# Query bias by a matmul of the identity instead of an 8-byte-piece load, and GpSimd's low expert weights in two instructions each

## The chip, the cores and the metric

The program runs on all 8 cores of one Trainium2 chip. Each core handles 4 of the 32 sequences, 256 tokens, with all the weights, and no core talks to another. The metric is device time in microseconds of the slowest core, median of the runs. Engines: PE is TensorE, PEld its weight load, DVE VectorE, ACT ScalarE, POOL GpSimd, SP SyncE; `SPq` and `ACTq` rows are DMA issues from those engines' queues.

## The reference, cut to what matters

A two-layer decoder, post-norm, fp32: linear attention with biases, cross attention, a block of self attention and a mixture of 8 experts, grouped self attention, latent cross attention, a ternary-weight feed-forward. The change touches two places.

```
q = heads(x @ q_w.T + q_b);  k = heads(x @ k_w.T + k_b);  v = heads(x @ v_w.T + v_b)
qp, kp = elu(q) + 1, elu(k) + 1
attn = qp @ (kp.T @ v) / (qp . sum(kp) + eps)            # linear attention, first sublayer
...
hg, hu = Wg[e] @ x, Wu[e] @ x                             # for each of the 8 experts
y = Wd[e] @ (silu(hg) * hu);  out = sum over e of cw[e] * y
```

## The kernel before, in words

A core's 256 tokens are two tiles (pairs of sequences) of 128 tokens. Every engine has its own instruction stream, written out by hand in program order; they meet in semaphores. There is no planner.

**Start of the program.** `SP` issues all large loads in one order: the transposed input `XT` (`ld.xt0`), key and value weights (`early0`), small tables, the context, query weights (`early_q`), the tables with the identity (`ld.tables`), `X`, and so on; three further pieces of constants (`small[:, S_COLS:S_LATE]`, 9 columns per partition, 36 bytes) stand tenth. `ACT` issues two loads from its own queue: one row of 1088 constants (key, value and output bias, norm weights) into partition 0, line 2299, and, line 2300, the query bias, which lies in memory as 128 pairs of 4-byte numbers and is read as 128 pieces of 8 bytes into one partition of `stat`. Both add to `ld.rows`, and PE waits for both (32) before its first bias matmul.

**Linear attention on PE** (`lin_pe`). A bias is put into PSUM by a matmul with one partition (a row of ones times the bias row), and the projection accumulates on it. The order is: 4 warm-up matmuls of ones (line 379), wait for `ld.rows`, key and value bias of both tiles (389, 393), the norm weights spread over the partitions (402), query bias of both tiles (398, 4 matmuls), wait for `XT` and `early0`, key and value projection of both tiles (407), wait for `early_q`, query projection (415) and the key-value sums (431). An fp32 matmul shows as two records. DVE follows with `low` (549) and `elu` (555) for keys and queries, ACT with the exponential (506).

**The experts** (`moe_pe`, lines 1553 and 1570). Each fp32 weight is a high and a low part (fp32r), and each product three matmuls. Expert e+1's weights are split while PE computes expert e. Each expert has 3072 columns in three pieces of 1024. ACT copies the high parts (1668), and the low parts are a subtraction of two SBUF tiles (1673, `split_low`). While expert e is in work, DVE does piece 1 of expert e+1, and POOL does piece 2 of expert e and piece 0 of expert e+1 back to back. PE starts the gate and up matmuls of expert e+1 when `moe.w_low` (DVE's piece) and `moe.w_low_pool` (POOL's) are there. In between DVE makes silu times up (1627, one input in PSUM) and the low part of the hidden activations (1630, both inputs in SBUF), in the order 1627 of m, then 1630 of m-1; DVE's 1673 stands after 1630 of m = 1. ACT makes silu (1603) and high parts (1608), and after the last m of experts 2 and 3 it also converts feed-forward weights (line 2033).

Of the kernel before, what the change touches and what calls it, by code (L numbers as in the profile page):

```python
# [139 lines left out]
def decoder(nc, dram, out):  # L140

    with ExitStack() as ctx:
# [61 lines left out]
        ld = sems("ld", "rows x0 xt0 early0 early_q ctx tables causal small early l1a latent_q latent_kq latent_o latent_s ffn expert0 expert1")  # L204
# [152 lines left out]
        q_row = stat[0:1, :].rearrange("o (t m) -> o m t", m=2)  # L357
# [23 lines left out]
        def lin_pe():  # L381
# [13 lines left out]
            def query_bias(u):  # L395

                for m in range(2):
                    pe.matmul(ps[:, query_halves[u], m * P:(m + 1) * P], q_row[:, m], one_row, start=m == 0, stop=False, skip_group_check=True)
# [68 lines left out]
            pe.wait_ge(ld.rows.sem, 32)  # L467
# [4 lines left out]
            for u in range(PAIRS):  # L472
                query_bias(u)
            pe.wait_ge(ld.xt0.sem, 16)
            pe.wait_ge(ld.early0.sem, 16)
            for u in range(PAIRS):
                project(u, key_halves[u], 0, s.k_psum)
                project(u, 2 + u, D, s.v_psum)
            pe.wait_ge(ld.early_q.sem, 16)
# [5 lines left out]
            pe.wait_ge(ld.tables.sem, 16)  # L485
# [11 lines left out]
        def lin_act():  # L497
# [33 lines left out]
            act.wait_ge(ld.small.sem, 32)  # L531
# [817 lines left out]
        def soft_pool(L):  # L1349
# [13 lines left out]
            def load(i, k):  # L1363
# [4 lines left out]
                if L.bias_x:  # L1368
                    pool.wait_ge(ld.l1a.sem, 112)
                    pool.wait_ge(ld.small.sem, 32)  # L1370
                    pool.tensor_tensor(X[:, p, :], X[:, p, :], SM.l1_ob, ALU.add).then_inc(s.xb.sem, 1)
# [471 lines left out]
        def rotate_kv_dve():  # L1843
# [4 lines left out]
            dve.wait_ge(ld.small.sem, 32)  # L1848
# [357 lines left out]
        def _(sp):  # L2206
# [4 lines left out]
            sp.dma_start(ctx_tok[:, :, :], dram["ctx"].rearrange("(t p) c -> p t c", p=P)).then_inc(ld.ctx.sem, 16)  # L2211
            sp.dma_start(big[:, 0:512], dram["early"][:, 0:512]).then_inc(ld.early_q.sem, 16)
# [3 lines left out]
            sp.dma_start(small[:, S_COLS:S_LATE], dram["small"][:, S_COLS:S_LATE]).then_inc(ld.small.sem, 16)  # L2216
# [199 lines left out]
```

## Time and profile before

| | us |
|---|---|
| median of 3 runs (282.39 to 282.84) | 282.8 |
| profiled execution, its own time | 282.63 |
| span of its slowest core, core 0 | 280.8 |
| spans of all cores | 279.1 to 280.8 |
| PE busy, share of the span | 250.8, 89% |
| DVE busy | 188.0, 67% |
| POOL busy | 109.7, 39% |

The span runs from a core's first to its last instruction; the own time of the execution is 1.83 us more. Times of rows are microseconds from the start of the span, on core 0. A row of the timeline merges neighbouring instructions of one line (`x8`), so it shows the start of the first and the time to the end of the last; merged rows overlap a little.

### The profile page before, as it was taken

Reading aid. Unit: us, or ns where it says so; the run is one execution under the profiler, and the core shown is the slowest. Engines: PE = TensorE matmul, PEld = TensorE weight load, DVE = VectorE, ACT = ScalarE, POOL = GpSimd, SP = SyncE. Lnnn points to the kernel's source line nnn. Section 1 sums busy time; section 2 is a strip of 40 time slices with the busy share of each in tenths; the row PEclk is TensorE's granted clock in tenths of the full one; section 3 lists DMA queues with packets and bytes.
Section 4 is the critical chain, followed back from the end, with each engine's and each line's share of the span. In section 5 each row is a group of like instructions: output and inputs, shape, how many; then the busy total and the mean of one; then the engine's idle time right before and its main releaser. Section 6 shows DMA issues by size and latency. Waiting matters only on the chain.

```text
span 280.8 us, 5184 instructions; the slowest of 8 cores (279.1 to 280.8 us)
## 1 busy us (share of the span) xinstructions
PE 250.8 (89%) x2037; PEld 206.8 (74%) x2037; DVE 188.0 (67%) x384; ACT 132.4 (47%) x276; POOL 109.7 (39%) x105
## 2 busy tenths in 40 slices
PE   2899979789799999888989998899999999988792
PEld 2686437567499998788989587658849999867472
DVE  0117775696547988798786376996626889595855
ACT  1022253487567467845742177574614333355250
POOL 2253200189416747347531233002935876020201
PEclk9999999999999999999999999999999999999888
DMA  6999920006600051562990693000000000000001
GB/s 124 276 333 320 322 87 2 0 4 221 224 7 2 0 224 32 196 224 88 292 339 33 195 327 152 4 2 0 2 0 0 2 0 2 4 0 2 1 0 37
DMA packets 5018, 28.66 MB, mean 102 GB/s; under 512 B 1153, under 2 KB 2177, under 8 KB 3202
## 3 DMA queue, kind: packets, MB, share of 16 engines
q1 hardware_dynamic: 4848, 28.33, 31.0%
q8 instruction: 16, 0.26, 0.4%
q14 instruction: 8, 0.07, 0.1%
q10 hardware_dynamic: 146, 0.01, 0.0%
HBM read 28.07 MB, written 0.26 MB: 101 GB/s over the span
## 4 chain that ended last, share of the span: by engine, by line
PE 37%; DVE 23%; issue 6%; ACT 5%; POOL 1%; POOLq 0%; DVEq 0%; ACTq 0%
PE ps L1553 10%; DVE big_r L1630 5%; DVE work L1945 3%; PE ps L1570 3%; PE ps L791 3%; PE ps L1783 3%; PE ps L1789 2%; PE ps L1892 2%; PE ps L971 2%; PE ps L1913 2%; DVE work L1627 2%; PE ps L1795 1%; DVE mid_r L1673 1%; DVE work_r L1933 1%; PE ps L821 1%
## 5 line engine op out<-in xcount | busy, mean ns | idle before, releaser
L1553 PE MATMUL ps<-big_r,mid_r 128*128 128x256 f32 x384 | 48.9, 286 | 4.8 <-DVE mid_r L1673 3.6
L1553 PEld LDWEIGHTS ps<-big_r,mid_r 128*128 128x128 f32 x384 | 46.6, 191 | 7.0 <-DVE mid_r L1673 4.7
L1673 POOL TENSOR_TENSOR mid_r<-big,mid_r 128x1024 fp32r<-128x1024 f32 x17 | 41.2, 2445 | 6.7 <-ACT mid_r L1668 6.7
L1630 DVE TENSOR_TENSOR big_r<-work,big_r 128x256 fp32r<-128x256 f32 x32 | 35.1, 1098 | 0.9 <-ACT big_r L1608 0.6
L241 POOL TENSOR_TENSOR stat<-stat,tables 128x2 f32<-128x2 f32 (+1 forms) x10 | 7.0, 697 | 70.0 <-DVE stat L234 38.5
L791 PE MATMUL ps<-causal,ident_bf 128*128 128x512 bf16 x117 | 29.4, 383 | 0.6 <-DVE X L1656 0.6
L1668 ACT ACTIVATE mid_r<-big 128x1024 fp32r<-128x1024 f32 x24 | 25.0, 1052 | 0.7 <-DMA big<-in_experts 0.7
L1570 PE MATMUL ps<-mid_r,big_r 128*128 128x256 f32 x192 | 24.2, 283 | 0.0
L1570 PEld LDWEIGHTS ps<-mid_r,big_r 128*128 128x128 f32 x192 | 23.6, 192 | 0.0
L1961 POOL TENSOR_TENSOR work<-work 128x512 f32<-128x512 f32 x12 | 19.3, 1606 | 8.0 <-DVE work L1945 7.8
L1627 DVE TENSOR_TENSOR work<-work,ps 128x256 f32<-128x256 f32 x32 | 13.4, 418 | 12.8 <-ACT work L1603 9.2
L1608 ACT ACTIVATE big_r<-work 128x256 fp32r<-128x256 f32 x32 | 13.3, 416 | 17.0 <-DVE work L1627 16.9
L791 PEld LDWEIGHTS ps<-causal,ident_bf 128*128 128x128 bf16 x117 | 11.2, 100 | 10.9 <-DVE X L1656 0.8
L1945 DVE TENSOR_TENSOR work<-ps,tables 128x512 f32<-128x512 f32 x24 | 15.5, 686 | 5.4 <-PE ps L1892 4.4
L1603 ACT ACTIVATE work<-ps 128x256 f32<-128x256 f32 x32 | 12.2, 380 | 10.4 <-PE ps L1553 10.0
L1892 PE MATMUL ps<-x_high,mid_r 128*128 128x256 f32 x96 | 15.8, 282 | 0.2 <-DVE XT_r L326 0.2
L898 PEld LDWEIGHTS ps<-tables,work 128*128 128x128 f32 x80 | 8.9, 141 | 7.1 <-issue 3.1
L898 PE MATMUL ps<-tables,work 128*128 128x128 f32 x80 | 11.2, 278 | 3.1 <-ACT work L1065 1.5
L1892 PEld LDWEIGHTS ps<-x_high,mid_r 128*128 128x128 f32 x96 | 13.3, 189 | 0.7 <-issue 0.7
L1833 DVE TENSOR_TENSOR mid_r<-ps,mid_r 128x384 fp32r<-128x384 f32 x16 | 8.6, 555 | 7.2 <-ACT mid_r L1819 6.4
L1230 DVE TENSOR_REDUCE scores_max<-ps 128x16 f32<-128x1024 f32 x8 | 9.8, 1222 | 2.4 <-PE ps L876 2.0
L1783 PE MATMUL ps<-big 128*128 128x192 f32 x64 | 11.0, 328 | 0.0
(248 smaller groups left out, 493.7 us busy)
## 6 DMA issues: line engine op xcount, KB each, us to landing
big<-in_experts SPq DMA_DIRECT2D x8, 1536.0 KB, 7.6
big<-in_latent SPq DMA_DIRECT2D x2, 2048.0 KB, 16.4
big<-in_latent SPq DMA_DIRECT2D x1, 2560.0 KB, 12.6
big<-in_ffn SPq DMA_DIRECT2D x1, 2048.0 KB, 26.0
big<-in_latent SPq DMA_DIRECT2D x1, 1536.0 KB, 11.3
big<-in_early SPq DMA_DIRECT2D x1, 1288.0 KB, 10.8
big<-in_early SPq DMA_DIRECT2D x1, 512.0 KB, 6.6
big<-in_early SPq DMA_DIRECT2D x2, 256.0 KB, 8.3
```

Source lines behind the costliest of these rows:

```text
L791: nc.tensor.matmul(ps[:, bank, :], ident_bf[:, :], causal[:, :], start=True, stop=True)
L898: mm = pe.transpose(ps[:, 2 + half, n * P:(n + 1) * P], sd[:, us, (4 * half + n) * P:(4 * half + n + 1) * P], T.ident)
L1553: mm = pe.matmul(ps[:, 2 * n + m % 2, 0:GT], w[:, kc * I + m * P:kc * I + (m + 1) * P], x_parts[:, b, kc, c * GT:(c + 1) * GT], start=y + ...
L1570: mm = pe.matmul(ps[:, 4 + t, 0:D], hidden[:, us, a, m, t * P:(t + 1) * P], expert[slot][b].down[:, m * D:(m + 1) * D], start=m + y == 0, ...
L1627: dve.tensor_tensor(h_full[:, m % 2], silu[:, m % 2], ps[:, 2 + m % 2, 0:GT], ALU.mult).then_inc(moe.h.sem, 1)
L1630: dve.tensor_tensor(hidden[:, us, 1, m - 1], h_full[:, (m - 1) % 2], hidden[:, us, 0, m - 1].bitcast(F32), ALU.subtract).then_inc(moe.h_lo ...
L1668: nc.scalar.activation(piece_of(w_parts[e % 2][:, 0], n), piece_of(raw[e % 2], n), ACT.Copy).then_inc(moe.w_high.sem, 1)
L1673: eng.tensor_tensor(piece_of(w_parts[e % 2][:, 1], n), piece_of(raw[e % 2], n), piece_of(w_parts[e % 2][:, 0], n).bitcast(F32), ALU.subtra ...
L1783: mm = pe.matmul(bank[:, kc * QC:(kc + 1) * QC], lw.wq[:, at0 * D + kc * P:at0 * D + (kc + 1) * P], lw.wkcq[:, at0 * QC:(at0 + 1) * QC], s ...
L1892: mm = pe.matmul(ps[:, 2 * t + x, 0:GT], fold_q[:, a, kc, at0:at0 + P], (x_high, XT_r)[b][:, kc, bass.ds(i * GT, GT)], start=y + kc == 0, ...
L1945: ins = dve.tensor_tensor(turned[:, t, 2 * n:2 * n + 2].rearrange("p x (b s) -> p x b s", s=S), halves_in, table, ALU.mult)
L1961: pool.tensor_tensor(turned[:, b, 0::2], turned[:, b, 0::2], turned[:, b, 1::2], ALU.add).then_inc(qry.add.sem, 1)
```

## The change

The query bias now comes from `SM.l0_qb`, two columns of the 9-column block in all partitions: a matmul with the identity as the weights and these two columns, each repeated 128 times, as the moving tile, one matmul per tile of tokens. Its place on PE is behind the key and value projections. The 9-column load has a semaphore of its own, `cols`, and moves from tenth to fifth place on SP's queue. ACT's second load is gone. POOL's low parts (those that count in `moe.w_low_pool`) are made in two instructions of 512 columns, with the count at the second one; a piece that counts in `moe.w_low` stays whole.

```
-            pe.wait_ge(ld.rows.sem, 32)
+            pe.wait_ge(ld.rows.sem, 16)
...
-                for m in range(2):
-                    pe.matmul(ps[:, query_halves[u], m * P:(m + 1) * P], q_row[:, m], one_row, start=m == 0, ...)
+                pe.matmul(ps[:, query_halves[u], 0:2 * P].rearrange("p (m t) -> p m t", m=2), T.ident,
+                          SM.l0_qb[:, :, None].broadcast_to([P, 2, P]), start=True, stop=False, ...)
...
-            for u in range(PAIRS):
-                query_bias(u)
             pe.wait_ge(ld.xt0.sem, 16)
             pe.wait_ge(ld.early0.sem, 16)
             for u in range(PAIRS):
                 project(u, key_halves[u], 0, s.k_psum)
                 project(u, 2 + u, D, s.v_psum)
+            pe.wait_ge(ld.cols.sem, 16)
+            pe.wait_ge(ld.tables.sem, 16)
+            query_bias(0)
+            query_bias(1)
             pe.wait_ge(ld.early_q.sem, 16)
...
-            eng.tensor_tensor(piece_of(w_parts[e % 2][:, 1], n), piece_of(raw[e % 2], n),
-                              piece_of(w_parts[e % 2][:, 0], n).bitcast(F32), ALU.subtract).then_inc(done.sem, 1)
+            shares = 2 if done is moe.w_low_pool else 1
+            for m in range(shares):
+                own = slice(m * WE // PIECES // shares, (m + 1) * WE // PIECES // shares)
+                ins = eng.tensor_tensor(low[:, own], full[:, own], high[:, own], ALU.subtract)
+            ins.then_inc(done.sem, 1)
...
-            act.dma_start(stat[0:1, :], dram["small"][:, S_COLS:S_COLS + 2]).then_inc(ld.rows.sem, 16)
```

The waits of ACT, POOL and DVE for the small constants are changed to the new counts (`ld.small` 16 in place of 32, and `ld.cols` 16).

## Rows read from the trace of the kernel before

**Rows 1.** The page's head, core 0.
```profile
span 280.8 us, 5184 instructions; the slowest of 8 cores (279.1 to 280.8 us)
```

**Rows 2.** Timeline, 0 to 24 us: start, us, engine, line, operation [idle before <-releaser].
```profile
0.74 0.51 ACTq L2299 DMA_DIRECT2D small<-in_small  x1
...
1.18 0.41 SPq L2209 DMA_DIRECT2D big<-in_early  x1
1.29 0.63 ACTq L2300 DMA_DIRECT2D stat<-in_small  x1
...
2.71 0.47 SPq L2212 DMA_DIRECT2D big<-in_early  x1
...
8.20 1.22 PE L389 MATMUL ps<-small,ones 1*128 1x256 f32 x2 [5.12 <-DMA stat<-in_small]
...
12.84 1.91 PE L398 MATMUL ps<-ones,stat 1*128 1x128 f32 x8
...
14.68 5.98 PE L407 MATMUL ps<-big,XT 128*128 128x256 f32 x16
...
20.50 1.05 PE L415 MATMUL ps<-XT,big 128*128 128x128 f32 x8
```

**Rows 3.** DMA issues by line: size and median us from issue to landing.
```profile
big<-in_early SPq DMA_DIRECT2D x1, 512.0 KB, 6.6
big<-in_early SPq DMA_DIRECT2D x2, 256.0 KB, 8.3
...
XT<-in_x_t SPq DMA_DIRECT2D x1, 256.0 KB, 3.0
...
small<-in_small SPq DMA_DIRECT2D x1, 4.5 KB, 5.2
```

**Rows 4.** Line 407 in 14.5 to 18, then 19.8 to 22.5 us: min/median/max ns, starts.
```profile
L407 PE MATMUL ps<-big,XT x8: 634/634/795, 14.7 to 17.8; 128*128 128x256 f32 x8
...
L407 PE MATMUL ps<-big,XT x4: 379/379/379, 19.6 to 20.3; 128*128 128x256 f32 x4
```

**Rows 5.** Windows: us, busy and instructions of PE, PEld, DVE, ACT, POOL, granted clock, DMA share, GB/s.
```profile
14.00:16.00 2.00, 2.00 (x7) 1.60 (x7) 0.00 (x0) 0.00 (x0) 1.78 (x6) 1.00 0.99 315
```

**Rows 6.** Waits, 76 to 156 us: us in total, times, longest.
```profile
PE ps L1553 <- DVE mid_r L1673: 3.6, 5, 1.0
```

**Rows 7.** Timeline of POOL and DVE, 126 to 134 us.
```profile
126.90 4.96 POOL L1673 TENSOR_TENSOR mid_r<-big,mid_r 128x1024 fp32r<-128x1024 f32 x2 [0.99 <-ACT mid_r L1668]
...
127.62 1.97 DVE L1630 TENSOR_TENSOR big_r<-work,big_r 128x256 fp32r<-128x256 f32 x1
...
130.03 2.11 DVE L1630 TENSOR_TENSOR big_r<-work,big_r 128x256 fp32r<-128x256 f32 x1
132.06 1.21 DVE L1673 TENSOR_TENSOR mid_r<-big,mid_r 128x1024 fp32r<-128x1024 f32 x1
```

**Rows 8.** Line 1630 by duration (min/median/max ns), and a POOL group of 512 columns.
```profile
L1630 DVE TENSOR_TENSOR big_r<-work,big_r x32: 410/426/2201, 82.5 to 150.8; 128x256 fp32r<-128x256 f32 x32
...
L1840 POOL TENSOR_TENSOR big_r<-big,big_r 128x512 fp32r<-128x512 f32 x8 | 9.9, 1275 | 2.2 <-ACT big_r L1815 2.2
```

**Rows 9.** Timeline of PE in the experts.
```profile
113.26 3.13 PE L1553 MATMUL ps<-big_r,mid_r 128*128 128x256 f32 x24 [0.96 <-DVE mid_r L1673]
...
123.68 6.02 PE L1553 MATMUL ps<-big_r,mid_r 128*128 128x256 f32 x48 [0.94 <-DVE mid_r L1673]
129.54 3.04 PE L1570 MATMUL ps<-mid_r,big_r 128*128 128x256 f32 x24
133.33 6.02 PE L1553 MATMUL ps<-big_r,mid_r 128*128 128x256 f32 x48 [0.75 <-DVE mid_r L1673]
```

**Rows 10.** Timeline of ACT in the experts.
```profile
113.90 1.99 ACT L2033 ACTIVATE down_q<-big,tst 128x2048 fp32r<-128x2048 f32 x1
115.79 0.36 ACT L1603 ACTIVATE work<-ps 128x256 f32<-128x256 f32 x1
...
125.42 0.38 ACT L1603 ACTIVATE work<-ps 128x256 f32<-128x256 f32 x1 [1.01 <-PE ps L1553]
```

More of the change, by code:

```diff
@@ L202, in decoder @@
         head_out = sbuf("head_out", [P, 2, D])
-        ld = sems("ld", "rows x0 xt0 early0 early_q ctx tables causal small early l1a latent_q latent_kq latent_o latent_s ffn expert0 expert1")
+        ld = sems("ld", "rows cols x0 xt0 early0 early_q ctx tables causal small early l1a latent_q latent_kq latent_o latent_s ffn expert0 expert1")
         setup = sems("setup", "ones causal ident")
@@ L355, in decoder @@
         lin_rec = scores_inv
-        q_row = stat[0:1, :].rearrange("o (t m) -> o m t", m=2)
         att_bank, lin_out_bank = (6, 1), (7, 0)
@@ L395, in query_bias @@
             def query_bias(u):
-                for m in range(2):
-                    pe.matmul(ps[:, query_halves[u], m * P:(m + 1) * P], q_row[:, m], one_row, start=m == 0, stop=False, skip_group_check=True)
+                pe.matmul(ps[:, query_halves[u], 0:2 * P].rearrange("p (m t) -> p m t", m=2), T.ident,
+                          SM.l0_qb[:, :, None].broadcast_to([P, 2, P]), start=True, stop=False, skip_group_check=True)
             def spread_norm_weights():
@@ L484, in lin_pe @@
             attend(0)
-            pe.wait_ge(ld.tables.sem, 16)
             cross_keys_pe()
@@ L530, in lin_act @@
             cross_values_act()
-            act.wait_ge(ld.small.sem, 32)
+            act.wait_ge(ld.cols.sem, 16)
         def lin_dve():
@@ L1369, in load @@
                     pool.wait_ge(ld.l1a.sem, 112)
-                    pool.wait_ge(ld.small.sem, 32)
+                    pool.wait_ge(ld.small.sem, 16)
                     pool.tensor_tensor(X[:, p, :], X[:, p, :], SM.l1_ob, ALU.add).then_inc(s.xb.sem, 1)
@@ L1672, in split_low @@
             eng.wait_ge(moe.w_high.sem, PIECES * e + n + 1)
-            eng.tensor_tensor(piece_of(w_parts[e % 2][:, 1], n), piece_of(raw[e % 2], n),
-                              piece_of(w_parts[e % 2][:, 0], n).bitcast(F32), ALU.subtract).then_inc(done.sem, 1)
+            low, full, high = piece_of(w_parts[e % 2][:, 1], n), piece_of(raw[e % 2], n), piece_of(w_parts[e % 2][:, 0], n).bitcast(F32)
+            shares = 2 if done is moe.w_low_pool else 1
[3 more added lines that the diff above has]
+            ins.then_inc(done.sem, 1)
         def moe_pool():
@@ L1847, in rotate_kv_dve @@
             t2 = mid[:, 3072:3072 + PAIRS * KV].rearrange("p (t n) -> p t n", t=PAIRS)
-            dve.wait_ge(ld.small.sem, 32)
+            dve.wait_ge(ld.small.sem, 16)
+            dve.wait_ge(ld.cols.sem, 16)
             dve.tensor_tensor(t1, ctx_tok[:, :, :], T.cos64[:, None, :].broadcast_to([P, PAIRS, KV]), ALU.mult).then_inc(fold.kv.sem, 1)
@@ L2211, in _ @@
             sp.dma_start(ctx_tok[:, :, :], dram["ctx"].rearrange("(t p) c -> p t c", p=P)).then_inc(ld.ctx.sem, 16)
+            sp.dma_start(small[:, S_COLS:S_LATE], dram["small"][:, S_COLS:S_LATE]).then_inc(ld.cols.sem, 16)
             sp.dma_start(big[:, 0:512], dram["early"][:, 0:512]).then_inc(ld.early_q.sem, 16)
@@ L2215, in _ @@
             sp.dma_start(big[:, 1536:2048], dram["early"][:, 1536:2048]).then_inc(ld.x0.sem, 16)
-            sp.dma_start(small[:, S_COLS:S_LATE], dram["small"][:, S_COLS:S_LATE]).then_inc(ld.small.sem, 16)
             sp.dma_start(tables[:, T_LATER:T_ROPE], dram["tables"][:, T_LATER:T_ROPE]).then_inc(ld.small.sem, 16)
```

## The prediction

> **What bounds the kernel now.** I read the page first, then the timeline of the first 24 us, the landing times of the loads, the waits of the expert stage, and at last that stage's timeline by engine. The head of the page [rows 1] gives a span of 280.8 us; the own time of this execution is 282.63, so 1.83 lies around it and I let it stand. PE is busy 89% of the span, but that is an average. Two stretches count here.
>
> The start: after the warm-up matmuls PE stands idle for 5.12 us and is released at 8.20 by the load of the query bias, the 8-byte pieces, issued at 1.29 [rows 2]. It lands 6.9 us after its issue. XT, 256 KB, issued with the first row load at 0.74, took 3.0 us [rows 3]. Then follow bias matmuls, of which the query's take 12.84 to 14.68, and only then the key projection at 14.68, behind which DVE's first work on the keys waits [rows 2]. So nothing of the linear attention moves before that small load, and its delay is on the path in full.
>
> The experts: PE starts the gate and up matmuls of 5 experts behind DVE's low weights (3.6 us of idle in all) [rows 6]. Behind that stands a shared resource. DVE's line 1630 takes 426 ns in the median and up to 2201 [rows 8]: both long ones in rows 7 end just after one of POOL's two instructions of 2.4 to 2.5 us ended: the first at 129.59, where POOL passes from one to the other (126.90 + 4.96 / 2 = 129.4), the second at 132.14, behind POOL's end at 131.86. DVE's piece follows at once and ends at 133.27, and PE goes at 133.33 [rows 7, 9]. From 126.90 to 133.27 the two engines take turns without a hole, 6.37 us.
>
> **Part 1, the query bias.** Terms, all on the path from PE's wait to the query projection:
>
> - The wait. With the 8-byte load gone PE waits for the row load alone, issued at 0.74, 4.2 KB. Its landing shows nowhere, as nobody waited for it last. Bounds: 3.0 us after the issue, as XT (3.74 on the clock), and no later than the load behind it on the same queue, 8.20. I take 3.74: XT's issue was at the same moment and XT is 60 times as large. Saving 8.20 - 3.74 = 4.46; the far end is 0.
> - Query bias taken out of this place: 14.68 - 12.84 = 1.84 saved [rows 2].
> - Key projection would begin at 14.68 - 6.30 = 8.38. XT is there at 3.74, the key and value weights at 1.18 + 6.6 = 7.8 [rows 2, 3]. They leave 0.6 us; if the row load came earlier still, the weights would be late next and cap the saving at 6.9.
> - Query bias put in again behind the projections: 2 matmuls, 4 records of 256 columns over 128 partitions. The nearest row is the query projection, 8 records of 128 columns, as many columns: 1.05 us at the fast clock [rows 2]. At the slow one it would be some 4 x 0.44 = 1.8 (starts of line 407: 14.7 to 17.8 for 8 records, 0.44 each [rows 4]). A moving tile that repeats one column 128 times is not in the trace; its bounds are 0.5 (half the row, if fewer bytes help) and 1.8. I take 1.05.
> - The new waits there, `cols` and `tables`: queued behind them on PE are the query projections and the sums, which all later work needs. The projections would end at 8.38 + 5.98 = 14.4. The 36-byte load, issued near 2.7 now, took 5.2 us [rows 3], so 7.9 to 9; the 256 KB loads behind it, issued 0.5 to 0.7 later than before, took 8.3 (2.71 + 0.7 + 8.3 = 11.7) [rows 2, 3], and the identity's load is smaller and next to them. All are covered by the projections by over 2.5 us; without that cover each microsecond would cost one. Loads behind the old place of the 36 bytes keep their issue times.
> - ACT's second issue (0.63 us of its queue) goes; ACT idles there, so that is worth nothing.
>
> Net: 4.46 + 1.84 - 1.05 = 5.25 us earlier at the end of the first query projection. The whole sublayer shifts with it, and I found no wait for a load in the attention stages behind it, so I let 5.25 reach the end; loads that are issued on a count of POOL or DVE move with them.
>
> The clock of TensorE: the granted clock is 1.00 through all of this stretch [rows 5], yet the same matmul takes 634 ns until 18 us and 379 ns at 19.6 [rows 4], so the lower level, 1.2 GHz, held while PE had been working since 8.20 and the higher, 2.4, came in the second half of line 407. I take it that line 407 repeats its 5.98 us wherever it starts.
>
> The Trainium skill, TensorE: Matmul & The Clock Gate, section "What's actually happening", says that the slow clock is the default and that sustained matmul activity releases it. By that rule the step follows PE's work and moves forward with it, which is the sum above; the trace agrees so far as the step came after work and not at the start. From the rows alone the step could as well belong to a time on the clock, and the sum would be that of the second rival.
>
> **Part 2, POOL's halves.** Per expert two instructions of some 2.4 us become four of 512 columns. The nearest row is line 1840, same form and width, 1275 ns [rows 8]: 4 x 1.275 = 5.10 in place of 4.96 [rows 7], in which DVE's turn in the gap is already contained. A waiting DVE instruction got the port at POOL's first gap [rows 7]; I take it that it will again. Then the first 1630 ends near 128.5 in place of 129.59, the second runs at the end of the second or third half, and DVE's piece runs before POOL's fourth half. The sum of turns is the same, and now POOL's half comes last: 5.10 + 1.21 + some 0.1 for the short ones = 6.4 against 6.37. PE needs both pieces, so its start moves by about +0.05, 5 times: +0.25. Ends: 0 for each, and +0.4 if DVE's piece still comes last behind all four halves (5.10 + 0.42 + 1.21 = 6.7 to 6.8).
>
> What DVE gains is that its piece ends 1.1 us earlier, and with it 1627 of the last m and ACT's work behind it. In most periods that is slack. In two it is not: after experts 2 and 3 ACT has line 2033, 1.99 us, which holds up the first silu of the next expert to 115.79, 2.53 us after PE's start at 113.26; without it the distance is 125.42 - 123.68 = 1.74 [rows 9, 10]. The high weights, POOL and thus the next PE start hang on that silu; the periods are 10.42 (113.26 to 123.68) against 9.65 (to 133.33) [rows 9]. With ACT free 1.1 earlier the 0.79 goes, twice: -1.58. PE's own work in a period is 6.02 + 3.04 = 9.06 [rows 9], so PE doesn't become the bound. Net of part 2: 0.25 - 1.58 = -1.33, with ends -1.6 and +2.0. Of POOL's low parts made before the experts three are halved, some 0.14 us each; the timeline shows POOL idle for 2 us behind them, which hides that.
>
> The Trainium skill, SBUF — State Buffer, section "Who interferes with whom", says that a VectorE instruction with two SBUF inputs and a GpSimd one that reads SBUF hold the shared port for their whole length, and that the later one blocks. The rows on 1630 agree (2.0 against 0.42 us). By that rule the total cannot fall through halving, only the order can change, and this speaks against a gain at the five gated starts themselves.
>
> Sum: 282.63 - 5.25 - 1.33 = 276.05. The median of the runs shown is 0.17 above the profiled one: **276.2**.
>
> **The rivals.**
>
> - The order gives nothing back (POOL's next half gets the port before DVE's piece, no change for ACT): +0.1 to +0.4 at five starts and no 1.58: 276.2 + 1.58 + 0.5 = 278.3. For it: the requests come close together. Against it: the gap between POOL's two in rows 7 went to DVE.
> - TensorE's step up stays where it was, near 19 us. Then line 407 runs 16 x 0.44 = 7.1 in place of 5.98, the bias 1.8 in place of 1.05 and the first query projection 1.8 in place of 1.05: 2.6 us less: 278.8. For it: the row load shifts only PE's work, and nothing in the rows ties the step to line 407.
> - The change doesn't do what it says: the row load is slow itself, as DMA queues are just starting, and lands near 8.2. Part 1 is then 1.84 - 1.05 = 0.8: 280.7. Against it: XT's 3.0 us.
> - Slower: POOL keeps the port through all four halves each time. Then 1630, 1627, 1630 and DVE's piece all run behind them: 5.10 + 3 x 0.42 + 1.21 = 7.6 against 6.37, 1.2 us at each of five gated starts, +6.0, and part 1's 5.25 does not pay for it: 282.8 - 5.25 + 6.0 = 283.5. It decides from 1.05 us per start. Against it: DVE's turn between the two instructions of rows 7.
>
> **How the numbers follow.** Forecast 0.54; order gives nothing 0.20; clock step 0.11; row load slow 0.06; slower by the port 0.04; a later wait swallows the shift (time near 282.5) 0.05. Faster than 282.2 or slower than 283.4 is 0.2%, about what a measurement of this kernel can tell from no change. Faster: 0.54 + 0.20 + 0.11 + 0.06 and a part of the last, 0.92; within 0.03; slower 0.05. Range: the low end has the weights' cap (another 0.6) and the cheap bias (0.5): 275.0. The high end takes in the first two rivals and some of both: 279.6.
>
> **What would show it.** PE's line 389 starts at 3.5 to 4.2 and waits for small, not stat; line 407 starts at 8.2 to 8.6 and DVE's first 549 near 10.5; the new bias takes about 1.05 with no idle before it; the first query projection ends near 16.3 in place of 21.55. In the experts POOL shows halves of 1.25 to 1.4, no 1630 above 1.4 us, DVE's piece starts before POOL's fourth half, the gated periods behind experts 2 and 3 shrink from 10.42 to 9.7 and the others stay within 0.1 of 9.65. The prediction is wrong if line 407 starts after 10, if it keeps 7 us, or if the expert stage gets longer.

## The result and the profile after

| | before | after |
|---|---|---|
| median, us (4 runs each, same chip) | 282.82 (282.39 to 282.97) | 276.61 (275.80 to 276.64) |
| profiled execution, its own time | 282.63 | 276.6 |
| span of core 0, the slowest | 280.8 | 274.8 |

The ratio is 0.9776 (0.9755 to 0.9797): 6.2 us less. Executions in which the two dies ran at clearly different clocks are left out of every time and ratio in this document. All rows below are of core 0 unless a core is named, as ahead of the prediction.

Timeline of PE at the start, kernel after (start, us, engine, line, operation); it answers to [rows 2]. Line 388 was 389, 396 was 398, 406 was 407 and 414 was 415:

```profile
3.00 1.22 PE L388 MATMUL ps<-small,ones 1*128 1x256 f32 x2
...
7.78 6.67 PE L406 MATMUL ps<-big,XT 128*128 128x256 f32 x16
14.28 1.03 PE L396 MATMUL ps<-small,tables 128*128 128x256 f32 x4
15.15 1.05 PE L414 MATMUL ps<-XT,big 128*128 128x128 f32 x8
```

PE goes from its warm-up straight into line 388: no idle stands behind the row, where [rows 2] had 5.12. The projections start at 7.78, 6.90 earlier. From there to line 396 they take 6.50 where before 14.68 to 20.50 was 5.82; the new bias takes 0.87 from start to start. So the query projection starts 6.90 - 0.68 - 0.87 = 5.35 earlier (20.50 to 15.15).

DMA issues, kernel after (size, median us to landing), which answers to [rows 3]:

```profile
big<-in_early SPq DMA_DIRECT2D x1, 512.0 KB, 6.1
```

The 512 KB of weights, issued at 1.18, are there at about 7.3. PE reaches line 406 at 7.78 because of its own matmuls, 0.5 us behind the weights.

Timeline of PE in the experts, kernel after, which answers to [rows 9]:

```profile
87.75 3.13 PE L1553 MATMUL ps<-big_r,mid_r 128*128 128x256 f32 x24
...
97.74 5.99 PE L1553 MATMUL ps<-big_r,mid_r 128*128 128x256 f32 x48 [0.38 <-issue]
107.41 5.99 PE L1553 MATMUL ps<-big_r,mid_r 128*128 128x256 f32 x48 [0.81 <-issue]
117.09 5.99 PE L1553 MATMUL ps<-big_r,mid_r 128*128 128x256 f32 x48 [0.82 <-issue]
126.77 5.99 PE L1553 MATMUL ps<-big_r,mid_r 128*128 128x256 f32 x48 [0.81 <-issue]
136.51 6.02 PE L1553 MATMUL ps<-big_r,mid_r 128*128 128x256 f32 x48 [0.88 <-DVE mid_r L1677]
```

A period is the time from the first gate and up matmul of one expert to that of the next; these rows begin with expert 2. The periods are 9.99, 9.67, 9.68, 9.68 and 9.74. Before they were 9.76, 10.42, 10.42, 9.65 and 9.65. The two long ones, each with a silu held up by the conversion behind expert 2 or 3, are gone. "issue" as releaser means that the profile shows nothing that PE waited for; line 1677 (1673 before) on POOL ended just before each of these starts, as the next rows show.

Timeline of POOL, DVE and ACT, kernel after, from 106 to 117 us; it answers to [rows 7, 10]:

```profile
106.86 1.99 ACT L2038 ACTIVATE down_q<-big,tst 128x2048 fp32r<-128x2048 f32 x1
...
109.12 0.39 ACT L1603 ACTIVATE work<-ps 128x256 f32<-128x256 f32 x1 [0.26 <-PE ps L1553]
...
110.59 6.40 POOL L1677 TENSOR_TENSOR mid_r<-big,mid_r 128x512 fp32r<-128x512 f32 x4 [1.62 <-ACT mid_r L1668]
...
111.31 0.86 DVE L1630 TENSOR_TENSOR big_r<-work,big_r 128x256 fp32r<-128x256 f32 x1
...
113.94 1.91 DVE L1677 TENSOR_TENSOR mid_r<-big,mid_r 128x1024 fp32r<-128x1024 f32 x1 [0.33 <-ACT mid_r L1668]
```

The conversion of line 2038 starts 0.55 before PE's start at 107.41; before, line 2033 started 0.64 behind it (113.90 against 113.26). So ACT is free when the first tile of hidden columns is there: its silu comes 1.71 us behind PE's start, where [rows 9, 10] had 2.53. DVE's piece ends at 115.85 and POOL's fourth half at 116.99, and PE starts at 117.09: POOL, no longer DVE, is what PE waits for. The 6.40 us of POOL are four halves, the last of them behind DVE's piece. So it is at four of the five starts. At the fifth the halves end first. Timeline of ACT, 132 to 138 us:

```profile
131.08 1.06 ACT L1668 ACTIVATE mid_r<-big 128x1024 fp32r<-128x1024 f32 x1 [0.48 <-DMA big<-in_experts]
```

Timeline of POOL and DVE, 128 to 138 us:

```profile
129.95 5.42 POOL L1677 TENSOR_TENSOR mid_r<-big,mid_r 128x512 fp32r<-128x512 f32 x4 [1.63 <-ACT mid_r L1668]
...
134.15 2.31 DVE L1677 TENSOR_TENSOR mid_r<-big,mid_r 128x1024 fp32r<-128x1024 f32 x1
```

POOL is done at 135.37 and DVE's piece at 136.46, 0.05 before PE's start at 136.51. Before this start ACT's high copy had waited 0.48 us for the expert's weights to arrive, so DVE asked later for its turn than at the other starts. The cores bear that out: on cores 4 and 7 ACT waits 0.50 and 0.37 us there and DVE's piece comes last too; on the five other cores it waits 0.18 us or nothing and POOL's half comes last.

Groups of line 1630 and of the low parts in the experts, kernel after (72 to 152 us; busy, mean ns, idle before and its releaser):

```profile
L1677 POOL TENSOR_TENSOR mid_r<-big,mid_r 128x512 fp32r<-128x512 f32 x24 | 36.5, 1552 | 7.7 <-ACT mid_r L1668 7.7
L1630 DVE TENSOR_TENSOR big_r<-work,big_r 128x256 fp32r<-128x256 f32 x32 | 23.4, 743 | 0.3 <-ACT big_r L1608 0.2
L1677 DVE TENSOR_TENSOR mid_r<-big,mid_r 128x1024 fp32r<-128x1024 f32 x6 | 12.1, 2024 | 1.4 <-ACT mid_r L1668 1.4
```

The same three groups, kernel before:

```profile
L1630 DVE TENSOR_TENSOR big_r<-work,big_r 128x256 fp32r<-128x256 f32 x32 | 35.1, 1098 | 0.9 <-ACT big_r L1608 0.6
L1673 POOL TENSOR_TENSOR mid_r<-big,mid_r 128x1024 fp32r<-128x1024 f32 x12 | 29.6, 2481 | 6.7 <-ACT mid_r L1668 6.7
L1673 DVE TENSOR_TENSOR mid_r<-big,mid_r 128x1024 fp32r<-128x1024 f32 x6 | 7.3, 1211 | 0.0
```

This is the plainest reading of part 2. The three groups that work from SBUF to SBUF hold their engines for 35.1 + 29.6 + 7.3 = 72.0 us before and 23.4 + 36.5 + 12.1 = 72.0 after. Line 1630 shows 11.7 us less; POOL shows 6.9 more and DVE's piece 4.8 more. Each duration contains waiting for the other engine, so equal sums alone prove little. The stretch in which the two take turns says it directly: 6.37 us before (126.90 to 133.27, [rows 7]) and 6.40 after (110.59 to 116.99). The halves made it no shorter; what changed is the order.

From the first matmul of line 1553 (77.67 before, 72.33 after) to the end of the last of line 1570 (154.78 and 148.29) it is 77.11 us before and 75.96 after: 1.15 less. With the 5.34 by which the stage starts earlier, it ends 6.5 earlier. But the span is only 6.0 shorter. On core 0 the rest is lost in the feed-forward at the end. Windows, kernel before (us, busy of PE, PEld, DVE, ACT, POOL, then the granted clock):

```profile
264.00:266.00 2.00, 1.50 (x6) 0.34 (x5) 1.79 (x7) 1.08 (x3) 0.77 (x1) 0.76 0.00 0
266.00:268.00 2.00, 2.00 (x9) 1.79 (x10) 1.60 (x8) 1.29 (x3) 0.10 (x1) 0.50 0.00 0
268.00:270.00 2.00, 1.70 (x8) 0.71 (x7) 0.83 (x2) 0.58 (x1) 0.00 (x0) 0.88 0.00 0
```

Windows, kernel after:

```profile
258.00:260.00 2.00, 1.36 (x6) 0.86 (x8) 1.59 (x8) 1.27 (x2) 0.86 (x1) 0.88 0.00 0
260.00:262.00 2.00, 2.00 (x9) 1.42 (x8) 1.31 (x6) 1.18 (x2) 0.00 (x0) 0.50 0.00 0
262.00:264.00 2.00, 1.70 (x7) 0.81 (x6) 0.88 (x2) 0.02 (x1) 0.00 (x0) 0.76 0.00 0
```

In both kernels the clock falls to 0.50, the lower level of 1.2 GHz. If it fell and rose once, it was low from 265.0 to 268.5 before and from 259.5 to 263.0 after, 5.5 earlier, while the work had moved by 6.5. So the low stretch lies 1 us further on in the work: line 2160 there moved by 6.29 only (268.75 to 262.46), line 2171 behind it by 6.05 (269.65 to 263.60), and line 2182 ahead of it by the full 6.53. That is read from the trace; no run was made on it. Nor is the 0.5 an effect that all cores share: from the end of the experts to the end of the span core 0 takes 126.02 us before and 126.51 after, core 1 126.39 and 126.24, and the cores of the kernel before alone lie between 125.9 and 126.4.

### The profile page after: what moved, and what is told of

Same layout as the page of the kernel before. It is cut to its first block, busy times and chain, and to the rows that moved or that the text cites. A ratio compares the mean times of both kernels' runs of the same rounds, so it can differ in the third digit from the quotient of the medians.

```text
span 274.8 us, 5179 instructions; the slowest of 8 cores (273.2 to 274.8 us)
## 1 busy us (share of the span) xinstructions
PE 248.7 (91%) x2022; PEld 206.2 (75%) x2033; DVE 181.5 (66%) x384; ACT 132.7 (48%) x276; POOL 116.7 (42%) x120
## 2 busy tenths in 40 slices
DMA packets 4874, 28.66 MB, mean 104 GB/s; under 512 B 1009, under 2 KB 2033, under 8 KB 3058
## 4 chain that ended last, share of the span: by engine, by line
PE 41%; DVE 17%; issue 6%; ACT 4%; DMA 3%; POOL 2%; POOLq 0%; DVEq 0%; ACTq 0%; SPq 0%
PE ps L1553 12%; PE ps L1570 5%; DVE work L1950 3%; PE ps L791 3%; DMA big<-in_experts 3%; PE ps L1787 3%; PE ps L1793 2%; PE ps L1897 2%; PE ps L971 2%; PE ps L1918 2%; PE ps L1799 1%; DVE work_r L1938 1%; PE ps L821 1%; PE ps L932 1%; PE ps L871 1%
## 5 line engine op out<-in xcount | busy, mean ns | idle before, releaser
L1553 PE MATMUL ps<-big_r,mid_r 128*128 128x256 f32 x384 | 48.3, 285 | 4.2 <-issue 2.8
L1677 POOL TENSOR_TENSOR mid_r<-big,mid_r 128x512 fp32r<-128x512 f32 (+1 forms) x32 | 48.6, 1550 | 7.7 <-ACT mid_r L1668 7.7
L791 PE MATMUL ps<-causal,ident_bf 128*128 128x512 bf16 x108 | 27.8, 386 | 1.7 <-DVE X L1656 0.8
L1630 DVE TENSOR_TENSOR big_r<-work,big_r 128x256 fp32r<-128x256 f32 x32 | 23.4, 743 | 0.3 <-ACT big_r L1608 0.2
L1603 ACT ACTIVATE work<-ps 128x256 f32<-128x256 f32 x32 | 12.2, 381 | 13.5 <-PE ps L1553 12.7
L1677 DVE TENSOR_TENSOR mid_r<-big,mid_r 128x1024 fp32r<-128x1024 f32 x7 | 13.4, 1909 | 1.4 <-ACT mid_r L1668 1.4
```

The lines of the kernel that those rows point to most:

```text
L791: nc.tensor.matmul(ps[:, bank, :], ident_bf[:, :], causal[:, :], start=True, stop=True)
L1553: mm = pe.matmul(ps[:, 2 * n + m % 2, 0:GT], w[:, kc * I + m * P:kc * I + (m + 1) * P], x_parts[:, b, kc, c * GT:(c + 1) * GT], start=y + ...
L1630: dve.tensor_tensor(hidden[:, us, 1, m - 1], h_full[:, (m - 1) % 2], hidden[:, us, 0, m - 1].bitcast(F32), ALU.subtract).then_inc(moe.h_lo ...
L1677: ins = eng.tensor_tensor(low[:, own], full[:, own], high[:, own], ALU.subtract)
```

## The experiments

Three groups of four kernels, each group on one chip with the kernel before beside it. On the chips of the first and the third group the mean granted clock of 20 us lies at 0.66 to 0.85 from about 160 us on in the kernels whose windows were read, and the kernel before takes 296.8 and 296.0. So times are compared within a group, and groups only by their ratio to the kernel before. Line numbers shift by one to three from kernel to kernel.

### First group: the parts apart, and the wait's place (kernel before: 296.8)

**e1_bias_only**, the query bias alone:

```
-            shares = 2 if done is moe.w_low_pool else 1
+            shares = 1
```

> Part 1 alone: the query bias by the identity, POOL's low weights in whole pieces of 1024 columns. Theory A (the parts add: PE's start of the experts moved by 5.3 us and the expert stage by itself gave 1.1): 277.5, within 277.2 to 277.9; PE starts the gate and up matmuls at 72.3 as in the changed kernel, and the periods behind experts 2 and 3 are 10.4 again. Rival B (the halves are worth nothing and the expert stage became shorter because it starts earlier against its loads): 276.6, with the periods behind experts 2 and 3 at 9.7 without halves.

Measured: 291.99, ratio 0.9835 (0.9821 to 0.9848), 4.8 us less. Timeline of PE in e1_bias_only:

```profile
7.78 5.55 PE L406 MATMUL ps<-big,XT 128*128 128x256 f32 x16
13.16 1.03 PE L396 MATMUL ps<-small,tables 128*128 128x256 f32 x4
...
96.37 3.14 PE L1553 MATMUL ps<-big_r,mid_r 128*128 128x256 f32 x24 [0.25 <-DVE mid_r L1677]
...
106.78 3.13 PE L1553 MATMUL ps<-big_r,mid_r 128*128 128x256 f32 x24 [0.94 <-DVE mid_r L1677]
```

The periods are 9.75, 10.41, 10.42, 9.65 and 9.64, the long ones there again, and the stage lasts 77.11 us (71.19 to 148.30), to the hundredth that of the kernel before. So the earlier start does not shorten the experts; what is gone there in the changed kernel is due to the halves.

One more thing decides what an early start is worth. Windows of e1_bias_only, core 2 (as above, with the DMA share and GB/s last):

```profile
22.00:24.00 2.00, 1.53 (x5) 0.91 (x4) 1.14 (x5) 0.93 (x4) 0.00 (x0) 0.50 1.08 303
```

Core 0 shows 1.00 there. Core 2 starts the query projection earlier than core 0 (13.71 against 14.03) and the experts later (72.27 against 71.19): the lower clock between some 21 and 25 us costs it 1.4 us. The same happened on cores 1 and 7, whose query projections start at 13.69 and 13.60, on core 7 of the changed kernel (13.79), and on none of the cores of these two kernels that start it later. In e3_late_wait, which has other matmuls in this place, it happened on the four cores that start it at 14.56 to 14.64 and not on the one that starts it at 14.17, so an early start alone doesn't bring it on, and the cause is open. PE was as busy as on core 0 ahead of it.

**e2_halves_only**, POOL's halves in the kernel before; its edit is the block with `shares` of the change and nothing else:

```
+            shares = 2 if done is moe.w_low_pool else 1
```

> Part 2 alone: the kernel before with POOL's low weights in halves. Theory A: 281.7, within 281.3 to 282.1; the periods behind experts 2 and 3 fall from 10.42 to 9.7, the other gated ones stay at 9.65 to 9.75. Rival B: 282.8 to 283.2, periods unchanged and each start 0.05 to 0.1 later.

Measured: 294.43, ratio 0.9916 (0.9903 to 0.9930), 2.4 us less. Timeline of PE in e2_halves_only:

```profile
102.47 5.99 PE L1553 MATMUL ps<-big_r,mid_r 128*128 128x256 f32 x48 [0.38 <-issue]
112.14 5.99 PE L1553 MATMUL ps<-big_r,mid_r 128*128 128x256 f32 x48 [0.81 <-issue]
```

The periods behind experts 2 and 3 are 9.67 and 9.68, and the stage lasts 76.02 us (77.09 to 153.11), 1.09 less than before. The mechanism is shown; the time is 1.3 us better than the stage explains. The stages behind it run at a granted clock of 0.71 to 0.85 on this chip, and no profile of the kernel before was taken there to compare them with. What the traces do show is how much that stretch differs from kernel to kernel with the same program in it: on the slowest core it takes 139.35 us here (core 2) and 140.86, 141.00 and 140.56 in e1_bias_only, e3_late_wait and e4_bias_first. A difference of 1.3 us lies within that, and the cause of it stays open.

**e3_late_wait**, the kernel before with the slow load kept, but the wait for it and its matmuls behind the projections:

```
-            pe.wait_ge(ld.rows.sem, 32)
+            pe.wait_ge(ld.rows.sem, 16)
...
-            for u in range(PAIRS):
-                query_bias(u)
             pe.wait_ge(ld.xt0.sem, 16)
...
+            pe.wait_ge(ld.qrow.sem, 16)
+            for u in range(PAIRS):
+                query_bias(u)
             pe.wait_ge(ld.early_q.sem, 16)
...
-            act.dma_start(stat[0:1, :], dram["small"][:, S_COLS:S_COLS + 2]).then_inc(ld.rows.sem, 16)
+            act.dma_start(stat[0:1, :], dram["small"][:, S_COLS:S_COLS + 2]).then_inc(ld.qrow.sem, 16)
```

> The kernel before, with the 8-byte-piece load and its four one-partition matmuls kept, but the load on a semaphore of its own and the matmuls and their wait behind the key and value projections. Theory C (what cost time was that PE waited for this load at its start, not the load itself): 277.5, as with part 1 alone, within 0.4; PE's first bias matmul starts at 3.0 and the query bias, 8 records of 128 columns, takes 1.0 at the higher clock. Rival D (the 128 small pieces hold up the big loads on the same DMA engines, and the matmul form matters): 0.6 to 1.5 slower than part 1 alone, with line 407 starting at 8.3 or later.

Measured: 293.05, ratio 0.9868 (0.9853 to 0.9883), 3.8 us less. Timeline of PE in e3_late_wait:

```profile
7.78 5.80 PE L407 MATMUL ps<-big,XT 128*128 128x256 f32 x16
13.50 1.20 PE L398 MATMUL ps<-ones,stat 1*128 1x128 f32 x8
```

With the 128 pieces still loaded, 3.8 of the 4.8 us are there. The load was not dear in itself, its place in front of everything was. The old matmuls take 1.14 from start to start at this place (13.50 to 14.64) against 0.87 for the new ones; before the projections they took 1.84. The 1.1 us to e1_bias_only are those between the slowest cores, core 6 here and core 2 there. The query projection starts at 14.58 against 13.71, 0.87 later, of which 0.26 is the longer bias and 0.61 the length of the projections, the spread told of below. The lower clock at 22 to 26 us strikes both. The experts start 0.96 later, and the stretch behind them takes 0.14 more: 1.1 in all.

**e4_bias_first**, e1_bias_only with the new bias and its two waits ahead of the projections:

```
+            pe.wait_ge(ld.cols.sem, 16)
+            pe.wait_ge(ld.tables.sem, 16)
+            query_bias(0)
+            query_bias(1)
             pe.wait_ge(ld.xt0.sem, 16)
             pe.wait_ge(ld.early0.sem, 16)
```

> Part 1 alone, but with the new bias matmuls and their waits for the 36-byte columns and the identity's table in the old place, ahead of the key and value projections. The identity's load is issued at 3.6 and takes 6.8 us, so PE waits until 10.4, the bias takes 1.0 to 1.8 and the projections begin at 11.9 to 12.2 in place of 7.8. Theory C (the place behind the projections is what hides the loads): 281.3, within 280.5 to 282. Rival (the loads are there earlier, or other work covers it): 277.5 to 279.

Measured: 293.75, ratio 0.9892 (0.9873 to 0.9911), 1.8 worse than e1_bias_only. Timeline of PE in e4_bias_first:

```profile
10.24 2.05 PE L396 MATMUL ps<-small,tables 128*128 128x256 f32 x4 [2.40 <-DMA tables<-in_tables]
12.08 5.27 PE L406 MATMUL ps<-big,XT 128*128 128x256 f32 x16
```

The identity's load ends this wait, so the new bias needs its new place. The loss was sized at twice what came. On core 0 it is all there: the projections start 4.3 us later, the experts 3.2 later (74.36 against 71.19), and its span grows by 4.4. But the slowest core of e1_bias_only is core 2, which had lost 1.4 us to the lower clock and starts the experts at 72.27; to it the loss is 2.1, less 0.3 behind the experts. Line 406 runs faster in e4_bias_first (mean over the cores 4.93 against 5.67), as more of it lies at the higher clock.

### Second group: what ACT's conversion costs (kernel before: 283.88)

**a0_change_again**, the changed kernel itself, as the group's measure:

> The changed kernel once more, as the yardstick for the three beside it on the same chip. Expected 6.2 us under the kernel before where the granted clock stays at 1.00, and with a lower clock in the last 100 us something less, 5.5 to 6.5.

Measured: 278.06, ratio 0.9784 (0.9754 to 0.9814), as on the first chip. But the periods are not the same on all cores. Timeline of a0_change_again, core 4, 88 to 100 us:

```profile
90.21 5.40 POOL L1677 TENSOR_TENSOR mid_r<-big,mid_r 128x512 fp32r<-128x512 f32 x4
...
94.38 2.31 DVE L1677 TENSOR_TENSOR mid_r<-big,mid_r 128x1024 fp32r<-128x1024 f32 x1
96.75 3.13 PE L1553 MATMUL ps<-big_r,mid_r 128*128 128x256 f32 x24 [0.21 <-DVE mid_r L1677]
97.38 1.99 ACT L2038 ACTIVATE up_q<-big,tst 128x2048 bf16<-128x2048 f32 x1
```

On cores 4 to 7 POOL's fourth half gets its turn ahead of DVE's piece at the first start. ACT's conversion then begins 0.63 behind PE's start, as in the kernel before, and the next period is 10.46 or 10.47; on cores 0 to 3, where DVE's piece comes first, it is 9.67 or 9.68. So the rival "the order gives nothing back" came true at one start on half of the cores, and where the order fails, the long period is back.

**e5_spread_whole**: e1_bias_only, with ACT's two conversions of 2048 columns (behind experts 2 and 3) cut into four of 1024, one behind each of experts 2 to 5. POOL's instructions stay whole.

```
-                    if m == MT and e in (2, 3):
+                    if m == MT and e in (2, 3, 4, 5):
...
+            own = slice(1024 * half, 1024 * half + 1024)
-            act.activation((up_q, down_q)[n], w, ACT.Sign, bias=tst[:, 7:8]).then_inc(...)
+            ins = act.activation((up_q, down_q)[n][:, own], (fw.up, fw.down)[n][:, own], ACT.Sign, bias=tst[:, 7:8])
```

> Part 1 with whole pieces on POOL, and ACT's conversion of feed-forward weights (line 2033 before) cut into four instructions of 1024 columns behind experts 2, 3, 4 and 5 in place of two of 2048 behind experts 2 and 3. Theory A2 (the halves win only because they free ACT earlier ahead of this conversion): the periods behind experts 2 and 3 are 9.65 without any halves, and the time is 0.2 to 0.4 under the changed kernel. Rival (the halves shorten the periods by themselves): those periods stay at 10.4 and the time is 1.1 above the changed kernel.

Measured: 278.23, ratio 0.9787 (0.9756 to 0.9818). Timeline of e5_spread_whole:

```profile
107.10 6.02 PE L1553 MATMUL ps<-big_r,mid_r 128*128 128x256 f32 x48 [0.75 <-DVE mid_r L1677]
...
107.74 1.14 ACT L2039 ACTIVATE up_q<-big,tst 128x1024 bf16<-128x1024 f32 x1
...
108.84 0.38 ACT L1603 ACTIVATE work<-ps 128x256 f32<-128x256 f32 x1
```

All periods are now 9.64 to 9.75 with whole instructions on POOL: silu comes 1.74 us behind PE's start again. The two long periods are gone as with the halves, by a wholly different edit. That shows what the halves were good for: they got ACT free before the silu.

**e6_spread_halves**, both: e5's edit on the changed kernel (`shares = 2`).

> The changed kernel with the same cut of ACT's conversion. Theory A2: no further gain from the halves, gated periods of 9.67 to 9.75 and the time within 0.2 of the changed kernel, 0.2 to 0.4 above the same cut with whole pieces. Rival: 1 us or more under the cut with whole pieces.

Measured: 277.73, ratio 0.9773 (0.9736 to 0.9810); periods 9.96, 9.68, 9.68, 9.68, 9.76. The two do not add up, as they must not if they take away one and the same wait; halves on top of the cut conversion gain nothing that this measurement can tell.

**e7_dve_two**: e5 with two pieces on DVE and one on POOL, to shorten what POOL holds: DVE's pieces behind m = 2 and m = 3, POOL's piece of the next expert gone.

```
-                    if m == 2 and 1 <= e < E - 1:
+                    if m in (2, 3) and 1 <= e < E - 1:
...
-                        split_low(dve, moe.w_low, e + 1, 1)
+                        split_low(dve, moe.w_low, e + 1, m - 2)
...
-                if 1 <= e < E - 1:
-                    split_low(pool, moe.w_low_pool, e + 1, 0)
```

> The cut of ACT's conversion with whole pieces, and from expert 2 on piece 0 of the next expert's low weights moved from POOL to DVE, which takes 1.2 us for it in place of 2.4. Theory P (the gated starts are bound by the sum of turns of DVE and POOL at the shared port): the turns fall from 6.4 to 5.2 us per expert, the gate of 0.6 to 0.9 us goes and PE's own 9.06 us sets the period, 9.1 to 9.3; 2 to 2.8 us under the variant with whole pieces. Rival (the start is bound by the latency of the chain silu, high weights, low weights of DVE): DVE's second piece stands behind its first, the period is 9.65 or more and nothing is gained.

Measured: 280.65, ratio 0.9874 (0.9844 to 0.9904), 2.4 worse than e5. Timeline of e7_dve_two:

```profile
101.87 2.40 POOL L1677 TENSOR_TENSOR mid_r<-big,mid_r 128x1024 fp32r<-128x1024 f32 x1 [1.90 <-ACT mid_r L1668]
...
107.15 1.22 DVE L1677 TENSOR_TENSOR mid_r<-big,mid_r 128x1024 fp32r<-128x1024 f32 x1
...
108.42 6.02 PE L1553 MATMUL ps<-big_r,mid_r 128*128 128x256 f32 x48 [0.86 <-DVE mid_r L1677]
```

POOL is done at 104.27, the port is free, and PE starts later all the same, because DVE's last piece stands behind another 1630 and ends at 108.37: 9.74 to 10.10 per period. The experts are bound by where the last low piece stands in DVE's order, not by the sum of the work at the port.

### Third group: the order on DVE (kernel before: 296.0)

**e11_dve_order_halves**: e6 with DVE's two pieces one step earlier, behind m = 1 and m = 2.

```
-                    if m == 2 and 1 <= e < E - 1:
+                    if m in (1, 2) and 1 <= e < E - 1:
...
-                        split_low(dve, moe.w_low, e + 1, 1)
+                        split_low(dve, moe.w_low, e + 1, m - 1)
...
-                if 1 <= e < E - 1:
-                    split_low(pool, moe.w_low_pool, e + 1, 0)
```

> The changed kernel with ACT's conversion cut in four, and piece 0 of the next expert's low weights on DVE behind m = 1, piece 1 behind m = 2 (the last try had them behind m = 2 and m = 3). Theory L (the gated start is the end of a chain in which what counts is when DVE's last piece can run, so fewer turns pay only if that piece does not move back): the last piece ends 1 us or more ahead of PE's own 9.06 us, the idle time ahead of the gated starts goes, the periods are 9.1 to 9.2, and the time is 2.2 to 3.0 under the changed kernel, 8.0 to 9.2 under the kernel before on the same chip. Rival (the sum of ACT's and DVE's work per period, some 9 us with its waits, bounds it whatever the order): periods of 9.6 or more, no gain.

Measured: 288.36, ratio 0.9726 (0.9685 to 0.9767). On core 0 the periods are 8.88 to 8.89, a little under the 9.06 that the prediction had added up from merged rows, which overlap. On core 1, the slowest, the loads of the expert weights come late. Waits of e11_dve_order_halves, core 1, 72 to 152 us (us in total, times, longest):

```profile
ACT mid_r L1668 <- DMA big<-in_experts: 4.3, 3, 2.4
```

Core 0 waits there 0.5 us, cores 3, 5 and 6 3.1 to 3.6. With that wait the stage takes 74.77 us on core 1 against 72.43 on core 0, so the loads of the weights are what comes next.

**e12_dve_order_whole**: the same order with POOL's instruction whole (on e5).

> The same order with POOL's one remaining piece whole. Theory L: POOL's 2.4 us hold up the first 1630 and with it DVE's piece 0 by 1.2 us more, the last piece ends within 0.2 of PE's own end, periods 9.1 to 9.3, within 0.6 of the variant with halves. Rival: halves now pay, 0.8 us or more.

Measured: 287.77, ratio 0.9716 (0.9696 to 0.9736), the best ratio of all. Timeline of e12_dve_order_whole:

```profile
100.24 2.40 POOL L1677 TENSOR_TENSOR mid_r<-big,mid_r 128x1024 fp32r<-128x1024 f32 x1 [0.99 <-ACT mid_r L1668]
...
100.96 1.97 DVE L1630 TENSOR_TENSOR big_r<-work,big_r 128x256 fp32r<-128x256 f32 x1
...
104.66 1.21 DVE L1677 TENSOR_TENSOR mid_r<-big,mid_r 128x1024 fp32r<-128x1024 f32 x1
...
105.92 6.01 PE L1553 MATMUL ps<-big_r,mid_r 128*128 128x256 f32 x48
```

DVE's last piece ends at 105.87, just before PE needs it, and PE shows no idle: from here on the period is 8.89, and PE's own work is what is left. The first two of these starts still wait, 0.72 and 0.35 us (the first period is 9.24). The stage lasts 72.86 us (71.53 to 144.39) against 77.11. The long 1630 of 1.97 is still there, as long as in [rows 7], and costs nothing now. Halves or whole makes no difference that this measurement can tell (287.77 against 288.36): halving POOL's instruction is no longer needed once the order is right. This kernel and the changed one never ran side by side; the ratios to the kernel before are 0.9716 (0.9696 to 0.9736) against 0.9776 (0.9755 to 0.9797) and 0.9784 (0.9754 to 0.9814) on other chips.

**e13_dve_order_nospread**: e11 without the cut of ACT's conversion.

> The order of DVE's pieces with POOL's halves, and ACT's conversion left in two instructions of 2048 columns. Theory L: with the port no longer at its limit, ACT's 2 us either end ahead of the next silu or delay it by under 0.4 us; within 0.5 of the variant with four instructions. Rival (ACT bounds the two periods): 0.8 to 1.5 us slower than it.

Measured: 289.07, ratio 0.9762 (0.9738 to 0.9786), 0.7 above e11, and the two intervals overlap. Timeline of PE in e13_dve_order_nospread:

```profile
106.83 3.13 PE L1553 MATMUL ps<-big_r,mid_r 128*128 128x256 f32 x24 [0.20 <-DVE mid_r L1677]
...
116.48 6.01 PE L1553 MATMUL ps<-big_r,mid_r 128*128 128x256 f32 x48 [0.20 <-DVE mid_r L1677]
```

Behind experts 2 and 3 the periods are 9.67 and 9.65 where the others are 8.9: the 2 us of ACT's conversion cost 0.77 each here too, as they did in the kernel before. The cost is plain in the periods and not clear of the noise in the time.

**e14_norm_later**: e11 with the norm matmul (line 401) between the projections of the two tiles, as the weights are there before PE is:

```
                 value_bias(u)
-            spread_norm_weights()
...
                 project(u, 2 + u, D, s.v_psum)
+                if u == 0:
+                    spread_norm_weights()
```

> The variant with halves and four conversions, and PE's norm-weight matmul (line 401 of the changed kernel, 1.1 us) moved from ahead of the projections to between those of the first and the second tile. The key and value weights land at 7.3, so the projections start at 7.3 in place of 7.8: 0.4 to 0.5 us gain if the query path is what counts; 0 if the cross attention's key weights on POOL, which wait for the norm weights, become late (they were ready 2 us ahead).

Measured: only two executions count, 286.19 and 289.11, too few for an interval, beside 288.36. Timeline of e14_norm_later:

```profile
6.91 3.75 PE L406 MATMUL ps<-big,XT 128*128 128x256 f32 x8
```

The projections start 0.87 us earlier. ACT's copy of the norm weights stands ahead of the exponential of the keys in its order and now waits until 11.80 (7.88 in e13), and the exponential with it; but that is not what PE waits for. On core 0 the query projection starts at 14.39 against 14.88 in e13, and then the granted clock is 0.50 from 22 to 28 us, and the experts start at 73.62 against 72.04. On cores 2 to 5, where the clock stays at 1.00, they start at 70.63 to 71.11, earlier than on the same cores of e11 (71.52 to 72.41). On cores 6 and 7 the second half of the projections takes 3.78 us in place of 2.00, and they start at 73.80 and 73.86. So the earlier start is worth something where the clock goes along; a gain in the time of the slowest core is not shown.

## Why the prediction was right, and where it missed

Forecast 276.2, measured 276.61. Step by step, on core 0:

| step | predicted | measured |
|---|---|---|
| row load lands | 3.74 | by 3.0, PE never waits |
| key projection starts earlier | 6.30 | 6.90 |
| length of the projections | unchanged, 5.98 | 6.67 |
| new query bias | 1.05 | 0.87 |
| query projection earlier | 5.25 | 5.35 |
| periods behind experts 2 and 3 | -0.74 each | -0.75, -0.74 |
| the three other gated periods | +0.05 each | +0.23, +0.03, +0.09 |
| expert stage shorter | 1.33 | 1.15 |
| carried to the end | all | 0.5 lost on core 0 |

**Right.** The wait for the pieces was the path: e3_late_wait shows it alone. The place behind the projections hides the new waits: e4_bias_first takes that cover away and loses 1.8. Part 2 works through ACT and not through the port: the turns take 6.37 us before and 6.40 after, and e5_spread_whole gets the long periods away without halves. DVE's piece came before POOL's fourth half at four of five starts, as the order of [rows 7] let expect, so the rival "the order gives nothing back" fell for the two periods that matter. That holds for the chip of this result: in a0_change_again, on another chip, the rival came true at one start on four cores. The slower rival fell with it: no gated start moved by 1.2. The fixed clock step near 19 us fell too: the records of line 406 take 634 ns up to 13.5 and 380 ns from 13.8 on, and line 414 takes its 1.05 right behind it.

**The row load** (step 1) was earlier than its bound from XT. The saving of the wait is 8.20 - 3.00 = 5.20 and not 4.46. From there PE's own matmuls carry it to 7.78, so the cap of 6.9 that the prediction named for the weights was reached, though by PE and not by them.

**The mis-sized term** is the projections' length, taken as 5.98 wherever they start. It measured 6.67 on core 0, 0.69 more, and ate what the row load gave. The rows of all cores of the kernel before show that 5.98 is one draw: line 407 takes 5.28 to 6.69 there (mean 5.81), and line 406 5.32 to 6.68 after (mean 6.15), 5.12 to 6.44 in e1_bias_only (mean 5.67), although its start is 7.8 on all cores of these two. Since e1_bias_only and the changed kernel have the same program up to there, the 0.5 between their means is no effect of the change; what sets when the higher level comes, on one core and not on another, is open. Shorter projections would not have paid in full either: core 7 of the changed kernel has the shortest, 5.32, and starts the experts no earlier than core 0 (72.33 on both), because of the lower clock at 21 to 25 us told of at e1_bias_only. The prediction had no term for a fall of the clock behind its stretch.

**The gated starts.** The two long periods gave what was taken, 0.79 less 0.05 each. The miss of 0.2 lies in the first and the last. In the first POOL's four halves take 91.16 to 97.63, 6.47 against 6.37 for the turns of [rows 7], and start 0.08 later behind PE's start than before (3.41 against 3.33); PE follows 0.11 behind POOL's end, where it had followed 0.06 behind DVE's. That adds up to the 0.23. In the last the order was the rival's, POOL's fourth half ahead of DVE's piece, after ACT had waited for weights, and it cost 0.09, not the 0.4 of the upper end.

**Line 1630** was to show nothing above 1.4 us. One at 132.78 shows 1.44, so that sign was drawn a little too tight; it is the one ahead of the fifth start.

**The end** was taken as carried over in full. On core 0 the feed-forward gave 0.5 back, as read from the rows by where the low clock lies in it; on core 1 it gave nothing back, so this is a draw of the core and not a cost of the change.

**Luck.** Two misses were to the good, 0.6 (start) and 0.2 (cheaper bias), and three to the bad, 0.7 (length), 0.2 (experts) and 0.5 (end). They are 2.2 us without their signs and leave 0.6 with them: 276.6 for the profiled execution against the 276.05 of the sum. That the forecast lies so near the measured time is in part luck.

## What to carry to other kernels

Where a load is late, first ask what must wait for it: moving its wait behind work that doesn't need it gave 3.8 of 4.8 us with the slow load kept. Where two engines take turns at a shared port, shorter instructions don't make the port's work less; ask which instruction a turn is standing in front of, and whether a change of order on one engine does more. Here it did: a piece moved from POOL to DVE, the right order on DVE and a cut conversion took 4.25 us off the stage, the halves 1.15. The moved piece in the wrong order gained nothing (e7_dve_two), so the order is what made it pay; the order with the piece left on POOL was not run. And take a duration that depends on the clock from all cores before it goes into a sum.

## What was not expected of the hardware

- A matmul whose moving tile repeats one column 128 times, fp32, 128 partitions: four records of 256 columns take 0.87 us from start to start, 0.22 each. Line 414, as many columns in pieces of 128, takes 0.98 (15.15 to 16.13). It costs no more than another tile of as many columns.
- The 4.2 KB row is there within 2.3 us of its issue in the changed kernel (0.74 to 3.00, 3.03 on core 4); over all the runs PE starts its first bias matmul at 3.32 at the latest (e6_spread_halves, core 0). The 128 pieces of 8 bytes behind it took 5.1 to 6.9 by core in the kernel before: PE was released between 6.36 and 8.20. Part of what the change brings is that the cores now start together.
- A DVE instruction that waits for POOL mostly gets in at the end of the instruction in work, though POOL's next one stands ready: at the end of the first of two of 2.4 us ([rows 7]) and with halves at four of five starts, but not at the fifth, where it had asked later because ACT had waited for weights. Why POOL's fourth half came first on cores 4 to 7 of a0_change_again, where no such wait is seen, is open.
- The granted clock can fall to 0.50 early in the program, with PE busy: between some 21 and 26 us on three cores of e1_bias_only, four of e3_late_wait and one of the changed kernel, and on one to three cores of most kernels of the other groups. It costs 1.4 us there (57.2 us from the query projection to the experts becomes 58.5 to 58.7), so a core that is ahead can be overtaken by one that started later.
